# A fused state-space layer and expert FFN on one core: exponentials no longer stored ahead, three table switches instead of one, one norm step moved to ScalarE

### What does this kernel compute?

```python
# x: (4, 1024, 256); D_INNER 512, D_STATE 16, DT_RANK 128, conv of 4 taps
h = layernorm(x) * (1 + ca) + sa                    # ln1 and modulation
h = layernorm(h) * norm_w + norm_b                  # second norm, inside the layer
xs, res = split(h @ in_proj_w)
xs = silu(causal_conv(xs) + conv_b)                 # silu of the inputs
dr, B, C = split(xs @ x_proj_w)
delta = softplus(dr @ dt_proj_w + dt_proj_b)
# for each d of 512 and each state n of 16, along the sequence:
h_t = exp(delta * A[d, n]) * h_{t-1} + delta * B[n] * xs ;  y = sum_n h * C[n] + xs * D
y = (y * silu(res)) @ out_proj_w + residual         # silu of the gate
x = x + ga * y
h = layernorm(x) * (1 + cb) + sb
sel = argmax(softmax(gelu(h_last @ Wp1 + bp1) @ Wp2 + bp2))      # one expert for each batch entry
x = x + gb * (h + 0.3 * ((gelu(h @ W1[sel] + b1) @ W2[sel] + b2) @ Wo + bo))
```

### Which lines change?

The places `hn` and `hnT` no longer hold exponentials; all of them go through the two tiles `pA` in their turn. Silu of the gate goes to position 33 with a table load before and after it, silu of the inputs stays at position 41 with its own pair, and the second gelu of a section goes to position 44 with its own pair; the FFN steps behind that gelu are one position later. The last step of the second norm, `(hm - mean) * rs`, goes from VectorE (4 operations of 128x256) to ScalarE, as `hm * rs + (-mean * rs)`, and for the third section and later from position 6 to positions 58 and 60 of the section before; GpSimd makes the `-mean * rs` with two more small operations.

```diff
-    ln1=-29, ..., ln2_rs=-19, hn=6, hnb=6, hxm=7, hx=9, move=8,
+    ln1=-29, ..., ln2_rs=-19, hn=-6, hnb=-4, hxm=7, hx=9, move=8,
-    silu_x=41, silu_g=41, dr=43, ...
+    silu_x=41, silu_g=33, dr=43, ...
     # HEAD_POS
-    ... silu_g=64 + 41,
+    ... silu_g=64 + 33,
     # POST_POS, second half of a section
-    dict(up0=4, ..., up1_out=8, gelu=9, down=13, downa=14, downb=15, downc=16, down_out=17, ...
+    dict(up0=4, ..., up1_out=8, gelu=12, down=14, downa=15, downb=16, downc=17, down_out=18, ...

     # ScalarE
     def exp(i, dt):
...
-                e = KI * n + dt - AHEAD
-                if S == NSEC - 1 or not 0 <= e < 4:
-                    wait(act, s_scan, KI * i + dt - 1)
-                else:
-                    act.wait_ge(s_pp, filled(S + 1, "hnT1" if e < 2 else "res3"))
-                nc.scalar.activation(exp_place(i, dt), delta[:, S % 2, dt, :], ACT.Exp,
+                wait(act, s_scan, KI * i + dt - 1)
+                nc.scalar.activation(pA[dt % 2][:, :], delta[:, S % 2, dt, :], ACT.Exp,
                                      scale=A_c[:, dt, n:n + 1]).then_inc(s_dA, 1)
     def scan_part(i, p):
                 if i < SLOTS:
-                    at = KI * (i % NS) + p - AHEAD
-                    if i // NS == NSEC - 1 or not 0 <= at < 4:
-                        exp(i, p)
-                    if i // NS < NSEC - 1 and at == -1:
-                        for e in range(4):
-                            exp(i // NS * NS + (AHEAD + e) // KI, (AHEAD + e) % KI)
+                    exp(i, p)
     def pre(step, k):
+                if step in ("hn", "hnb"):
+                    if step == "hn":
+                        act.wait_ge(s_nrm, 4 * k + 4)
+                        if k > 0:
+                            act.wait_ge(s_pp, filled(k - 1, "dt3"))
+                            act.wait_ge(s_brow, 32 * k)
+                    for j in (0, 1) if step == "hn" else (2, 3):
+                        last = nc.scalar.activation(hn[:, j, :], hm[:, j, :], ACT.Identity, scale=rs_p[:, 1, j:j + 1],
+                                                    bias=rs_p[:, 3, j:j + 1])
+                    last.then_inc(s_hn, 1)
                 if step == "silu_x":
...
                         nc.scalar.activation(xs[:, :, :], xs[:, :, :], ACT.Silu).then_inc(s_xs, 1)
+                        exp_and_ln()
                 if step == "silu_g":
                     nc.scalar.activation(sres[:, k % 2, :, :], sres[:, k % 2, :, :], ACT.Silu).then_inc(s_sres, 1)
-                    if 0 < k < 3:
+                    if k != 0:
                         exp_and_ln()
                 if step == "dr_out":
                     act.wait_ge(s_pp, filled(k, b))
-                    wait(act, s_scan, 64 * (k - 1) + AHEAD + 2)

     # VectorE
-                if step in ("hn", "hnb"):
-                    dve.wait_ge(s_prs, 4 * k + 4)
-                    ...
-                        last = nc.vector.scalar_tensor_tensor(hn[:, j, :], hm[:, j, :], mv_p[:, j, 0:1],
-                                                              rs_p[:, 1, j:j + 1].to_broadcast((P, D)),
-                                                              ALU.subtract, ALU.mult)

     # GpSimd
                 if step == "ln2_rs":
+                    gp.tensor_tensor(rs_p[:, 0, :], mv_p[:, :, 1], eps_c[:, :], ALU.add).then_inc(s_nrm, 1)
+                    gp.tensor_tensor(rs_p[:, 2, :], zero_c[:, :], mv_p[:, :, 0], ALU.subtract).then_inc(s_nrm, 1)
+                    gp.wait_ge(s_nrm, 4 * k + 1)
+                    gp.tensor_tensor(rs_p[:, 1, :], rs_p[:, 0, :], mhalf[:, :], ALU.pow).then_inc(s_nrm, 1)
+                    gp.wait_ge(s_nrm, 4 * k + 3)
+                    gp.tensor_tensor(rs_p[:, 3, :], rs_p[:, 2, :], rs_p[:, 1, :], ALU.mult).then_inc(s_nrm, 1)
```

More of the change, by code:

```diff
@@ L33 @@
 PRE_POS = dict(
-    ln1=-29, ln1b=-28, ln1_rs=-26, ln2a=-23, ln2b=-23, ln2s=-22, ln2sb=-22, ln2_rs=-19, hn=6, hnb=6, hxm=7, hx=9, move=8,
+    ln1=-29, ln1b=-28, ln1_rs=-26, ln2a=-23, ln2b=-23, ln2s=-22, ln2sb=-22, ln2_rs=-19, hn=-6, hnb=-4, hxm=7, hx=9, move=8,
     hnT0=10, hnT0_out=11, hnT1=11, hnT1_out=12,
@@ L40 @@
     conv2=34, conv2b=35, conv2c=36, conv2_out=37, conv3=37, conv3b=38, conv3c=39, conv3_out=40,
-    silu_x=41, silu_g=41, dr=43, drb=44, dr_out=45, bc=45, bcb=46, bc_out=47, dt0=47, dt0_out=48, ct=48, ct_out=49,
+    silu_x=41, silu_g=33, dr=43, drb=44, dr_out=45, bc=45, bcb=46, bc_out=47, dt0=47, dt0_out=48, ct=48, ct_out=49,
     dt1=49, dt1_out=50, dt2=50, dt2_out=51, dt3=51, dt3_out=52,
@@ L58 @@
     res0=64 + 3, res0b=64 + 3, res0_out=64 + 4, res1=64 + 4, res1b=64 + 4, res1_out=64 + 5, res2=64 + 5, res2b=64 + 5,
-    res2_out=64 + 6, res3=64 + 6, res3b=64 + 6, res3_out=64 + 7, silu_g=64 + 41,
+    res2_out=64 + 6, res3=64 + 6, res3b=64 + 6, res3_out=64 + 7, silu_g=64 + 33,
 )
@@ L67 @@
          sel0=27, sel0_out=28, sel1=29, sel1_out=30, sel_exp=31, sel=31),
-    dict(up0=4, up0b=5, up0_out=6, up1=6, up1b=7, up1_out=8, gelu=9, down=13, downa=14, downb=15, downc=16, down_out=17,
-         eout=18, eoutb=19, fin=20, oproj=21, oproja=22, oprojb=23, oprojc=24, x1=25, x1_rs=26, xh=29, xhT=30, xhT_out=31),
+    dict(up0=4, up0b=5, up0_out=6, up1=6, up1b=7, up1_out=8, gelu=12, down=14, downa=15, downb=16, downc=17, down_out=18,
+         eout=19, eoutb=20, fin=21, oproj=22, oproja=23, oprojb=24, oprojc=25, x1=26, x1_rs=27, xh=29, xhT=30, xhT_out=31),
 )
@@ L190, in build @@
         mv_p = sb("mv_p", [P, JT, 2])
-        rs_p = sb("rs_p", [P, 2, JT])
+        rs_p = sb("rs_p", [P, 4, JT])
         yg_c = sb("yg_c", [P, KI, CH])
@@ L202, in build @@
         rs_a = sb("rs_a", [P, 4, JC])
-        zero_c = sb("zero_c", [P, JC])
+        zero_c = sb("zero_c", [P, JT])
         nav = sb("nav", [P, 1])
@@ L229, in build @@
                                                         sem("s_prs"), sem("s_hm"), sem("s_hn"))
+        s_nrm = sem("s_nrm")
         s_hxm, s_hx, s_hxd, s_move, s_pp, s_ppf = (sem("s_hxm"), sem("s_hx"), sem("s_hxd"), sem("s_move"), sem("s_pp"),
@@ L359, in build @@
         bcT = hn[:, :, :].rearrange("p j d -> p (j d)")[0:2 * NS, TL:2 * TL]
-        AHEAD = 42
-        def exp_place(i, dt):
-            S, e = i // NS, KI * (i % NS) + dt - AHEAD
-            if S == NSEC - 1 or not 0 <= e < 4:
-                return pA[dt % 2][:, :]
-            return (hn if e < 2 else hnT)[:, :, :].rearrange("p a c -> p (a c)")[:, e % 2 * TL:(e % 2 + 1) * TL]
         @block.sync
@@ L499, in _ @@
         def _(gp):
[L500 to L504, removed]
             gp.memset(ident[:, :], 0.0).then_inc(s_id0, 1)
@@ L544, in pre @@
                 if step == "ln1_rs":
-                    rsqrt(mv_p, rs_p, s_pst, s_prs, 2 * k)
-                if step == "ln2_rs":
-                    rsqrt(mv_p, rs_p, s_pst, s_prs, 2 * k + 1)
+                    wait(gp, s_hn, 2 * k)
+                    gp.wait_ge(s_pst, 2 * k + 1)
+                    gp.tensor_tensor(rs_p[:, 0, :], mv_p[:, :, 1], eps_c[:, :], ALU.add).then_inc(s_prs, 1)
+                    gp.wait_ge(s_prs, 2 * k + 1)
+                    gp.tensor_tensor(rs_p[:, 1, :], rs_p[:, 0, :], mhalf[:, :], ALU.pow).then_inc(s_prs, 1)
+                if step == "ln2_rs":
+                    gp.wait_ge(s_pst, 2 * k + 2)
+                    gp.wait_ge(s_prs, 2 * k + 2)
+                    wait(gp, s_nrm, 4 * k)
+                    gp.tensor_tensor(rs_p[:, 0, :], mv_p[:, :, 1], eps_c[:, :], ALU.add).then_inc(s_nrm, 1)
[4 more added lines that the diff above has]
+                    gp.tensor_tensor(rs_p[:, 3, :], rs_p[:, 2, :], rs_p[:, 1, :], ALU.mult).then_inc(s_nrm, 1)
                 if step == "hxm":
@@ L583, in post @@
                     gp.tensor_tensor(rs_a[:, 0, :], mv_a[:, :, 1], eps_c[:, 0:JC], ALU.add).then_inc(s_ars, 1)
-                    gp.tensor_tensor(rs_a[:, 2, :], zero_c[:, :], mv_a[:, :, 0], ALU.subtract).then_inc(s_ars, 1)
+                    gp.tensor_tensor(rs_a[:, 2, :], zero_c[:, 0:JC], mv_a[:, :, 0], ALU.subtract).then_inc(s_ars, 1)
                     gp.wait_ge(s_ars, 4 * a + 1)
@@ L692, in pre @@
                         act.wait_ge(s_pp, filled(k - 1, "res3"))
-                    if k > 1:
-                        act.wait_ge(s_scan, 64 * (k - 2) + AHEAD + 4)
                     nc.scalar.activation(hnT[:, kk, :], bank_of(k, b)[:, :], ACT.Identity, scale=nw_c[:, kk:kk + 1],
@@ L901, in scan @@
                     first = carry[:, n, dt:dt + 1]
-                nc.vector.tensor_tensor_scan(h[:, i % HB, dt, :], exp_place(i, dt), h[:, i % HB, dt, :], first,
+                nc.vector.tensor_tensor_scan(h[:, i % HB, dt, :], pA[dt % 2][:, :], h[:, i % HB, dt, :], first,
                                              ALU.mult, ALU.add).then_inc(s_scan, 1)
@@ L939, in pre @@
                         dve.wait_ge(s_x1st, 16) if k == 1 else dve.wait_ge(s_x, 16 * max(k, 1))
+                        wait(dve, s_nrm, 4 * k)
```

(8 more changed lines are left out.)

### Where does the old version spend its time?

The page is one execution under the profiler, slowest core; times in us unless marked ns, Lnnn a source line. Parts: engine busy times, 40 slices in busy tenths (PEclk is TensorE's granted clock), DMA queues, the critical chain, the costliest instruction groups (busy, mean ns, idle before and its releaser), DMA issues.

```text
span 1263.6 us, 13946 instructions
## 1 busy us (share of the span) xinstructions
PE 945.1 (75%) x4280; PEld 638.9 (51%) x4280; DVE 1053.5 (83%) x1342; ACT 687.4 (54%) x1112; POOL 938.7 (74%) x562
## 2 busy tenths in 40 slices
PE   4847774887568786897678695898679695766788
PEld 1424443543444455654555464654565464555667
DVE  3689998999979987999888987999899877998820
ACT  1535673456435665467555574556656484546352
POOL 5069979987977588896977679787988669788300
PEclk9978996898679796998789896898889896979799
DMA  5112121311131321410141321220122231421010
GB/s 141 45 38 88 58 61 42 109 42 44 42 125 43 100 73 59 133 51 26 48 148 48 100 65 63 101 84 26 51 100 68 79 85 48 152 72 38 9 42 34
DMA packets 64827, 87.79 MB, mean 69 GB/s; under 512 B 15722, under 2 KB 52590, under 8 KB 63726
## 3 DMA queue, kind: packets, MB, share of 16 engines
q1 hardware_dynamic: 43138, 44.94, 10.9%
q10 hardware_dynamic: 21616, 41.97, 10.4%
HBM read 70.80 MB, written 16.09 MB: 69 GB/s over the span
## 4 chain that ended last, share of the span: by engine, by line
PE 33%; DVE 24%; POOL 16%; issue 15%; ACT 7%; DMA 3%; ACTq 1%; DVEq 0%; POOLq 0%; SPq 0%
DVE h L902 8%; POOL h L531 8%; DVE y L912 7%; PE pH L1115 6%; PE pq L1283 4%; PE pq L1270 4%; PE pp L1201 3%; PE pp L1188 3%; DVE hm L947 3%; POOL delta L560 3%; PE pp L1219 2%; POOL z L540 2%; PE pY L1123 2%; ACT pA L652 2%; PE pA L1270 1%
## 5 line engine op out<-in xcount | busy, mean ns | idle before, releaser
L531 POOL TENSOR_TENSOR h<-du,b_bc 128x1024 f32<-128x1024 f32 x256 | 609.6, 2391 | 129.7 <-PE pH L1115 92.2
L652 ACT ACTIVATE pA<-delta,A_c 128x512 f32<-128x512 f32 x484 | 331.3, 691 | 274.4 <-DVE h L902 267.8
L1115 PE MATMUL pH<-ident,h 128*128 128x128 f32 x1536 | 263.3, 303 | 125.6 <-DVE y L912 87.9
L902 DVE TENSOR_TENSOR_SCAN h<-pA,h 128x512 f32<-128x512 f32 x240 | 288.3, 1213 | 53.3 <-ACT pA L652 47.2
L902 DVE TENSOR_TENSOR_SCAN h<-pA,carry,h 128x512 f32<-128x512 f32 x244 | 307.2, 1272 | 24.5 <-ACT pA L652 24.4
L912 DVE SCALAR_TENSOR_TENSOR y<-pH,C_t,y 128x512 f32<-128x512 f32 x384 | 280.5, 731 | 34.7 <-PE pH L1115 33.8
L1115 PEld LDWEIGHTS pH<-ident,h 128*128 128x128 f32 x1536 | 201.3, 156 | 209.6 <-DVE y L912 127.7
L540 POOL TENSOR_TENSOR z<-h,c_bc 128x512 f32<-128x512 f32 x128 | 166.5, 1301 | 12.6 <-DVE h L902 12.6
L1188 PE MATMUL pp<-hnT,w_in 128*128 128x512 f32 x248 | 127.8, 614 | 6.7 <-ACT y L777 3.3
L1123 PE MATMUL pY<-ident,z 128*128 128x128 f32 x512 | 88.0, 300 | 40.5 <-POOL z L540 40.4
L1201 PE MATMUL pp<-xpre,diag_w 128*128 128x512 f32 x224 | 113.9, 623 | 0.0
(11 more groups left out here) (206 smaller groups left out, 1264.1 us busy)
## 6 DMA issues: line engine op xcount, KB each, us to landing
b_bc<-brow_d ACTq DMA_DIRECT2D x64, 512.0 KB, 3.7
c_bc<-crow_d ACTq DMA_DIRECT2D x64, 128.0 KB, 4.0
yg_d<-yg_s SPq DMA_DIRECT2D x7, 1024.0 KB, 3.9
yg_c<-yg_d SPq DMA_DIRECT2D x12, 512.0 KB, 5.5
w<-in_L_ffn_W SPq DMA_DIRECT2D x8, 512.0 KB, 3.5
x_t<-in_L_attn_x SPq DMA_DIRECT2D x7, 512.0 KB, 5.2
hx_d<-x_t SPq DMA_DIRECT2D x7, 512.0 KB, 4.4
hx_c<-hx_d SPq DMA_DIRECT2D x12, 256.0 KB, 5.6
```

The costliest lines, as they stand in the source:

```text
L531: gp.tensor_tensor(h[:, i % HB, two, :], du[:, S % 2, two, :], b_bc[:, i // 2 % 2, i % 2:i % 2 + 1, :].to_broadcast((P, 2, TL)), ALU.mult) ...
L652: nc.scalar.activation(exp_place(i, dt), delta[:, S % 2, dt, :], ACT.Exp, scale=A_c[:, dt, n:n + 1]).then_inc(s_dA, 1)
L902: nc.vector.tensor_tensor_scan(h[:, i % HB, dt, :], exp_place(i, dt), h[:, i % HB, dt, :], first, ALU.mult, ALU.add).then_inc(s_scan, 1)
L1115: last = nc.tensor.transpose(pH[(NV * j + lt) % 2][:, dt * P:(dt + 1) * P], h[:, j % HB, dt, lt * P:(lt + 1) * P], ident[:, :])
```

### What were the times without the change?

| | before |
|---|---|
| time, median of 3 | 1259.91 us (1259.59 to 1260.28) |
| the profiled execution | 1265.35 us, span 1263.6 us |
| VectorE (DVE) busy | 1053.5 us, 83% |
| TensorE (PE) busy | 945.1 us, 75% |
| GpSimd (POOL) busy | 938.7 us, 74% |
| ScalarE (ACT) busy | 687.4 us, 54% |
| scan from `pA`, first half of a sequence / with carry | 1213 ns x240 / 1272 ns x244 |
| adding one transposed tile to y (L912) | 731 ns x384 |
| exponential (L652) | 691 ns x484 |
| idle time of DVE that ended with an exponential | 71.6 us, 63 times |
| chain of waits | PE 33%, DVE 24%, POOL 16%, issue 15%, ACT 7% |
| DVE busy from 150 to 297 us (a section) | 136.8 of 147 us |

### What was predicted before the run?

VectorE was taken to set the pace in the loop: 24.6 us taken away less 15 us of stalls, net about -9.6 us, three quarters of it kept, gave 1252.5 us, range 1243 to 1264.

### Did it help?

Run time went up by 0.8%.

The changed kernel takes 1270.39 us (median of 4 runs, 1269.38 to 1271.92) against 1259.75 us: a ratio of 1.008, 95% interval 1.0066 to 1.0093. It is slower by about 10.6 us; the forecast was 1252.5 us.

A forecast was written before the change was run, and what follows sets the result against it.

The forecast's parts named there:

- 24.6 us of VectorE work taken away: VectorE's list: 11.0 us from shorter scans plus 13.6 us from the norm's step in the loop.
- 15 us of new stalls: VectorE waiting while ScalarE is away: 9.5 us for silu at position 33 plus 5.5 us for gelu.
- VectorE sets the pace: In the loop VectorE is busy 136.8 of 147 us of a section, and the exponentials wait for its list.
- but for a quarter: Three quarters of the net -9.6 us kept, as some freed time falls where TensorE or GpSimd is late.
- The stall at position 33: Silu of the gate: 1.9 us in sections 1, 2, 4 and 6, 1.9 us more in the first, 9.5 us in all.
- Shorter scans: Scans reading a stored exponential run longer than those from PSUM; 5.8 + 2.3 + 2.9 = 11.0 us taken away.
- The norm step: The norm's step on VectorE, 15.5 us in 32 operations, 28 of them in the loop: 13.6 us taken away.
- Gelu at position 44: Gelu alone, 3.62 us on ScalarE, stalls VectorE 1.1 us in five sections, 5.5 us.
- hidden behind 6 us of norm work: At position 41 VectorE has some 6 us of norm work, so silu of the inputs hides.
- The strongest way to a slower kernel: Freed VectorE time swallowed by TensorE and GpSimd waits, breaks costing full shortfall plus late evacuation: about 1268 us; slower 0.22.
- the twelve new breaks: The 7 + 5 new breaks, each costing its full shortfall plus a late evacuation in the 1268 us case.
- The table loads: Around silu of the gate on ScalarE, two loads of 1.28 us and silu of 1.89 us: 4.45 us.

The follow-up runs named there:

- the exponential part of the change alone: Kernel before with no exponentials stored ahead, gate silu at 33, inputs silu at 41, second gelu at 44, norm step kept on VectorE: 1270.49 against 1260.49 us.
- the second trace of before: The kernel before, unchanged, traced again on the same chip: 1258.65 us, span 1256.9 us.

### Why was the prediction wrong?

The forecast was 1252.5 us, 7 us faster, from 24.6 us of VectorE work taken away less 15 us of new stalls. The kernel became slower by 10.6 us. The stall that made it slower had been forecast almost to size; what failed is the gain. The prediction held that VectorE sets the pace, so that time taken from its list is gained but for a quarter. Moving the norm step alone brought 2 us (1260.5 to 1258.6 us) for 13.6 us forecast, and dropping the store and moving the gelu, on top of silu of the gate at 33, brought nothing (1270.5 against 1270.6 us) for 11.0 us forecast, less 5.5 us. The page of before already had TensorE at 33% and VectorE at 24% of the chain that ended last.

**The main cause is silu of the gate at position 33.** Put there alone, on the kernel before, it made 1260.56 us into 1270.56 us; taken from position 33 in the changed kernel, it brought 1270.4 us down to 1254.9 us. ScalarE in section 2 of the changed kernel (start, duration, idle before):

```profile
267.10 0.69 ACT L647 ACTIVATE pA<-delta,A_c 128x512 f32<-128x512 f32 x1 [1.14 <-DVE h L900]
267.81 1.28 ACT L735 ACT_TABLE_LOAD   x1
269.11 1.91 ACT L735 ACTIVATE sres<-sres 128x2048 f32<-128x2048 f32 x1
271.04 1.28 ACT L622 ACT_TABLE_LOAD   x1
272.33 0.69 ACT L647 ACTIVATE pA<-delta,A_c 128x512 f32<-128x512 f32 x1
```

and VectorE beside it:

```profile
265.79 1.28 DVE L900 TENSOR_TENSOR_SCAN h<-pA,carry,h 128x512 f32<-128x512 f32 x1
266.98 0.73 DVE L910 SCALAR_TENSOR_TENSOR y<-pH,C_t,y 128x512 f32<-128x512 f32 x1
267.62 2.46 DVE L900 TENSOR_TENSOR_SCAN h<-pA,carry,h 128x512 f32<-128x512 f32 x2
269.98 0.73 DVE L910 SCALAR_TENSOR_TENSOR y<-pH,C_t,y 128x512 f32<-128x512 f32 x1
273.06 1.28 DVE L900 TENSOR_TENSOR_SCAN h<-pA,carry,h 128x512 f32<-128x512 f32 x1 [2.34 <-ACT pA L647]
```

Only two exponentials can be ready. VectorE has 3.7 us of work with them (266.98 to 270.71), ScalarE is back with the next one 6 us after the scan before (267.1 to 273.1), and 2.34 us are lost.

Step by step:

1. *The stall at position 33, forecast as 1.9 us in sections 1, 2, 4 and 6, twice that in the first, none in 3, 5 and 7: 9.5 us.* Right in place and kind, a little small: 4.5 and three times 2.4 us, 11.7 us in the trace, 10.0 us in the timed runs of that part alone. The sections in which the expert choice keeps VectorE busy showed nothing. The estimate had added durations (3.9 and 5.8 us) where VectorE's instructions overlap by 0.1 us each and the semaphores add a little.

2. *Shorter scans, forecast as 11.0 us gained, as scans that read a stored exponential run longer.* This is a step that failed, in its cause and in its worth. The averages that it used (1936, 1502 and 1753 ns) mix short scans with long ones. Of the 28 scans that read a stored exponential 18 last 1.19 to 1.28 us, as short as those from PSUM; ten are long, the one at position 45 in each of the first six sections (2.22 us) and all four in the seventh (1.86 to 3.31 us). Section 5 of the kernel before, the scans of positions 44 and 45 and GpSimd beside them (start, duration):

```profile
726.63 3.35 DVE L902 TENSOR_TENSOR_SCAN h<-hnT,h 128x512 f32<-128x512 f32 x2
727.11 1.79 POOL L540 TENSOR_TENSOR z<-h,c_bc 128x512 f32<-128x512 f32 x1
728.86 3.27 POOL L531 TENSOR_TENSOR h<-du,b_bc 128x1024 f32<-128x1024 f32 x1
```

The same place with only the norm step moved, the store kept:

```profile
723.47 2.33 DVE L920 TENSOR_TENSOR_SCAN h<-hnT,h 128x512 f32<-128x512 f32 x2
724.63 2.23 POOL L535 TENSOR_TENSOR z<-h,c_bc 128x512 f32<-128x512 f32 x1
```

The first pair's second scan began in the middle of GpSimd's `z` and was 1.0 us longer; the second pair's began just before `z`, and `z` was the longer one. So 6 of the 11 us did not need the change of place, only another order of the two engines. Nor did the time arrive: the step at position 45 is 8.1 us shorter in the changed kernel, but positions 46 to 50 grew by 13.2 us, so nothing of it was left. With the store gone and the gelu moved, on top of silu of the gate at 33, the kernel measured the same as with silu of the gate alone (ratios 1.0083 and 1.0084 to before).

The 13.2 us are of three kinds. At position 50, in the sections with a second gelu, 4.0 us: two FFN operations of ScalarE (0.84 us) moved by one position with the gelu and now stand before an exponential. At positions 46 to 48 of the first six sections 11.4 us (2.2 us came back there in the seventh), VectorE waiting for transposes. Of these, 4.3 us appear also with the norm step alone, where the store is kept and TensorE's clock is no lower there: VectorE comes sooner and waits for TensorE, 1.06 us at position 47 of section 5. That leaves some 7 us (an estimate, 11.4 less 4.3). Part of them goes with a slower TensorE. Before, section 5, TensorE (start, duration, idle before):

```profile
719.25 5.07 PE L1219 MATMUL pp<-xs,w_x 128*128 128x512 f32 x8 [2.86 <-ACT xs L733]
...
726.71 1.90 PE L1219 MATMUL pp<-xs,w_x 128*32 128x512 f32 x4
```

The changed kernel, same section:

```profile
727.06 6.68 PE L1208 MATMUL pp<-xs,w_x 128*128 128x512 f32 x8 [0.87 <-ACT xs L731]
733.57 0.60 PE L1112 MATMUL pY<-ident,z 128*128 128x128 f32 x4
736.35 0.99 PE L1104 MATMUL pH<-ident,h 128*128 128x128 f32 x4 [2.18 <-DVE h L900]
737.27 3.21 PE L1208 MATMUL pp<-xs,w_x 128*32 128x512 f32 x4
```

Silu of the inputs no longer stands behind four stored exponentials, so TensorE gets its input sooner, finishes sooner and is idle while VectorE does the norm. When it resumes, the same four matmuls last 3.21 instead of 1.90 us. The granted clock of that stretch was 1.00 (2.4 GHz) in before and 0.79 on average in the changed kernel, that is, for part of it the lower level of 1.2 GHz (columns: stretch, its length, busy us of PE, PEld, DVE, ACT, POOL, granted clock, DMA share, GB/s):

```profile
724.00:732.00 8.00, 6.63 (x26) 2.80 (x25) 7.96 (x13) 2.66 (x6) 6.88 (x4) 1.00 0.01 2
```

```profile
734.00:742.00 8.00, 5.82 (x17) 1.91 (x16) 7.81 (x15) 5.77 (x8) 5.04 (x6) 0.79 0.30 84
```

The changed kernel, and the kernel before with the exponential part of the change alone, have such a stretch of low clock between positions 42 and 46 in each of the first six sections, the changed kernel with silu of the gate back at 41 in sections 3 to 6 (in its first two, positions 46 to 48 had come back too); in the kernels with a store none reaches past position 43 in the first six sections. How much of the 7 us the clock makes, and how much the order of the work, was not tried by itself.

3. *The norm step, forecast as 13.6 us gained.* This failed as well. VectorE lost the work, and positions 6 and 9 to 13 shrank by 8.6 us; position 8 then grew by 6.0 us, for a copy that the prediction did not name. Moved alone, the norm step made 1260.5 into 1258.6 us. In the changed kernel, VectorE, third section:

```profile
354.96 6.97 DVE L997 COPY xpre<-xpre 128x12 f32<-128x12 f32 x1
```

and GpSimd beside it:

```profile
353.71 2.38 POOL L517 TENSOR_TENSOR h<-du,b_bc 128x1024 f32<-128x1024 f32 x1
356.02 2.37 POOL L554 TENSOR_TENSOR x_t<-x_t,hm 128x1024 f32<-128x1024 f32 x1
358.31 1.29 POOL L526 TENSOR_TENSOR z<-h,c_bc 128x512 f32<-128x512 f32 x1
359.54 2.37 POOL L517 TENSOR_TENSOR h<-du,b_bc 128x1024 f32<-128x1024 f32 x1
```

A copy of 12 elements in each partition began while GpSimd worked and ended at 361.93, with the fourth of its operations (361.91). In the kernel before, GpSimd had waited 1.76 us for the norm step there, and the copy took 1.36 us. In that section it took 6.96 or 6.97 us in each kernel that had it on VectorE and the norm step moved, and 1.35 to 1.37 us in each that had the norm step in its old place. With the copy on ScalarE (188 ns) the changed kernel took 1260.2 us, level with before at a ratio of 0.9994. The Trainium skill, "SBUF — State Buffer", section "SBUF: two separate sides", says that some operations of VectorE share a port pair with GpSimd as an exclusive lock, which the one that starts first holds for its whole instruction. The trace agrees that the copy ends with an operation of GpSimd (361.93 and 361.91), but three of the four went ahead though they began after the copy; where the two differ, the measurement decides. Scans that read PSUM kept 1.21 us beside such operations. Why the copy was let in after one operation in the kernel before and after four here is open.

4. *Gelu at position 44, forecast as 1.1 us lost in five sections.* Wrong in place and size: in sections 3 to 6 the steps at 41 to 44 did not grow at all, as the norm's statistics on VectorE (1.4 us, then 0.4 us) cover it. In the seventh section VectorE has no norm work at 41 to 44, and the gelu left it idle for 1.58 us. There silu of the inputs stalled it too, for 3.48 us at position 41, where the forecast had it hidden behind 6 us of norm work in every section; as the scans of positions 42 to 44 are 3.0 us shorter there, these positions grew by 2.2 us in all. VectorE of the changed kernel there:

```profile
1019.11 1.22 DVE L900 TENSOR_TENSOR_SCAN h<-pA,h 128x512 f32<-128x512 f32 x1 [3.48 <-ACT pA L647]
...
1025.47 1.22 DVE L900 TENSOR_TENSOR_SCAN h<-pA,h 128x512 f32<-128x512 f32 x1 [1.58 <-ACT pA L647]
```

In the last section, where the gelu stood alone already, they shrank by 0.8 us. The FFN steps that moved with the gelu cost 4.0 us at position 50 and saved 4.8 us at position 61; the prediction had neither.

5. *The strongest way to a slower kernel was forecast as about 1268 us, by full shortfalls and by freed time lost in waits for TensorE and GpSimd.* The time came near it, the account only in part. Freed time was lost in waits for TensorE, but only five of the twelve new breaks stalled VectorE at their place (four for silu of the gate, one for the gelu), and the copy held up for 6.97 us is not in it. That 1268 us lies 2 us from the measured time is in part luck.

6. *The table loads, 1.28 us each, and silu of both kinds, 1.9 us each.* These durations held. The Trainium skill, "ScalarE: Activation LUTs", section "What ACT_TABLE_LOAD costs", gives 1283 ns for the load, which the trace shows, and 2.66 us for a switch with its drain. Here the instruction behind a load starts 1.30 us after the load's start. A break with two switches takes 4.5 us (267.79 to 272.33) and not 7.2 us, an estimate from that page's figure (2 x 2.66 + 1.91), and the measurement decides.

### What carries over to other kernels?

Put a stretch in which an engine leaves its partner alone where the partner has other long work, not where a table of positions has room: the same silu cost 10 us at a bare position and nothing beside 6 us of norm work in the first six sections, where it also shared one pair of table loads. Count busy time taken from the leading engine as gain only after asking, at that position, what ends its wait next; here 16 us of busy time left VectorE (1052.8 us in the second trace of before, 1036.7 us after) and the end came later. Before reading a cause into an average, look at the single instructions and at what runs beside them. When an engine's stall is removed, look for what its unbroken row of operations now holds up.

### What was not expected of the hardware?

- A VectorE copy of 12 elements per partition, SBUF to SBUF, lasted 6.97 us beside four GpSimd operations in a row, 1.36 us where it got in behind the first, 0.15 us beside an operation of 4 elements per partition, and 0.19 us on ScalarE.
- Of 28 scans that read both inputs from SBUF 18 lasted 1.19 to 1.28 us, as with one input in PSUM; only those that began while GpSimd was at work on a product of 512 or 1024 elements per partition were longer, 1.86 to 3.31 us. It works in both directions: behind such a scan GpSimd's product took 3.27 us instead of 2.36 us.
- Where TensorE got its input earlier, later matmuls of it were slower: 3.21 us for four instead of 1.90 us, behind a longer idle time (2.18 against 1.37 us) and at a lower granted clock (0.79 against 1.00 over 8 us). That the one brought the other was not tried by itself.
